# A pipelined attention, feed-forward and grid-update kernel: setup steps placed elsewhere, and two steps of gelu's stage in another order

### What does this kernel compute?

```python
scale, shift = split(silu(sin_emb(timestep)) @ W_ada + b_ada)
x = _ln(src) * (1.0 + scale) + shift
q, k, v = x @ Wq + bq, x @ Wk + bk, x @ Wv + bv          # 16 heads of 16
scores = q @ k.T / 4 + attention_bias                    # 16 x 256 x 256 an item
probs = softmax(where(src_mask, -inf, scores))
x = x + ((probs @ v) @ Wo + bo)
h = _ln(x) * g2 + beta2
x = x + (_gelu2(h @ W1 + b1) @ W2 + b2)                  # _gelu2(y) = y * sigmoid(1.702 y)
# then one step on the 256 x 256 grid f = x, central differences with one-sided edges
df = -(grad(A0*f, 1) + grad(A1*f, 2)) + 0.5 * (grad2(B0*f, 1) + grad2(B1*f, 2)
      + grad(grad(B2*f, 2), 1) + grad(grad(B2*f, 1), 2))
out = maximum(f + df * dt, 0)
```

### Which lines change?

In every item: GpSimd adds b2 in slot 31 instead of 28, which is behind its last low halves in slot 30, and ScalarE writes gelu's last high half in slot 27 instead of 28, where q and k are evacuated. In the setup: the folded bias is computed at the end of TensorE's prologue; the second half of the first item's q and k is split into a part of xT that is not in use yet, so that this split doesn't wait for the first scatter; the next item's source is loaded earlier; the grids and stencils are loaded in the second item, the stencils into u1 and u2; the edge coefficients are computed in slots 12 to 15 of the second item; the grid coefficients are computed there by GpSimd in slots 16 to 19, and the stencils are copied by ScalarE in slots 25 and 27.

```diff
-AT_POOL = {"power1": 0, "mask": 18, "power2": 15, "x2b": 28, "one_plus_tanh": [20, 24, 26, 27],
+AT_POOL = {"power1": 0, "mask": 18, "power2": 15, "x2b": 31, "one_plus_tanh": [20, 24, 26, 27],
-          "tanh": [17, 19, 22, 25], "gelu high": [20, 22, 25, 28], "relu": 25}
+          "tanh": [17, 19, 22, 25], "gelu high": [20, 22, 25, 27], "relu": 25}
-        sten_raw = (x2, x2b)
+        sten_raw = (u1, u2)
+        qk_first = xT[:, 1]
...
# SyncE, prologue
                 load_weight(4)
+                sp.wait_ge(s_xn, 2)
+                load_src(1)
                 sp.wait_ge(s_zero, 3)
                 sp.wait_ge(s_qhl, 1)
                 scatter(sp, 0, (0,))
                 sp.wait_ge(s_cur, 1)
                 load_bias(0, 1)
-                sp.wait_ge(s_xn, 2)
-                load_src(1)
                 load_weight(3)
                 sp.wait_ge(s_qhl, 2)
-                scatter(sp, 1, (0, 1))
+                scatter(sp, 1, (0, 1), from_=qk_first)
# SyncE, body
-                            if i == 0:
-                                (load_w2, load_grids)[gr - 2]()
+                            if i == 0 and gr == 2:
+                                load_w2()
+                            if i == 1 and gr == 2:
+                                sp.wait_ge(s_w2, len(w2_raw))
+                                load_grids()
# GpSimd, body, second item only
+            def grid_coefficients(h):
+                if h == 16:
+                    pool.wait_ge(s_edge, 1)
+                    link(pool.tensor_scalar(gA0, gA0, -2.0, 1.0, ALU.mult, ALU.mult))
+                    link(pool.tensor_tensor(gL, gC, gR, ALU.add))
+                if h == 17:
+                    pool.wait_ge(s_grid, 2)
+                    link(pool.tensor_tensor(gR, gC, gR, ALU.subtract))
+                    link(pool.tensor_scalar(gL, gL, 0.5, 1.0, ALU.mult, ALU.mult))
+                if h == 19:
+                    pool.wait_ge(s_grid, 4)
+                    link(pool.tensor_scalar(gR, gR, 0.5, 1.0, ALU.mult, ALU.mult))
+                    link(pool.tensor_scalar(gC, gC, -1.0, 1.0, ALU.mult, ALU.mult))
+                    pool.wait_ge(s_grid, 6)
# TensorE, prologue and body
                 qk_product(0, 0, 1, M0)
+                folded_bias()
...
-                    if zero and h == 5:
-                        folded_bias()
# ScalarE, body: from the first item to the second
-                if h == 25:
-                    act.wait_ge(ld_g, 16 * 7)
-                if h in (25, 27):
-                    act.activation(sten_w[:, (h - 25) // 2], sten_raw[(h - 25) // 2][:], ACT.Copy)
+                    if i == 1:
+                        stencil_setup(h)
# VectorE
             def x_split(i, par):
                 dve.wait_ge(s_xTf, (i + 1) * 2)
+                if i == 1:
+                    dve.wait_ge(scat[1], scattered(1, 0))
...
             def qk_split(i, c):
                 dve.wait_ge(s_qkf, i * 4 + 2 * c + 2)
-                if c == 1:
-                    dve.wait_ge(scat[0], (i + 1) * (16 * 4 * PARTS))
-                elif not (i == 0):
-                    dve.wait_ge(scat[1], i * (16 * 4 * PARTS))
+                into = qk_first if i == 0 and c == 1 else qk
+                if c == 1 and not (i == 0):
+                    dve.wait_ge(scat[0], scattered(0, i))
+                elif c == 0 and not (i == 0):
+                    dve.wait_ge(scat[1], scattered(1, i - 1))
+                    if i == 1:
+                        dve.wait_ge(scat[0], scattered(0, 0))
...
-                if h == 24:
-                    dve.wait_ge(ld_g, 16 * 7)
-                if h in (26, 27):
-                    edge_coefficients(h - 26)
-                if h == 28:
-                    grid_coefficients()
+            def grid_setup(h):
+                if h == 12:
+                    dve.wait_ge(ld_g, 16 * 7)
+                if h in (12, 13, 14, 15):
+                    edge_coefficients((h - 12) // 2, h % 2)
+                if h == 15:
+                    dve.sem_inc(s_edge, 1)
```

More of the change, by code:

```diff
@@ L198, in build @@
         s_v = sem("s_v"); s_vev = sem("s_vev")
-        s_pad = sem("s_pad"); s_mneg = sem("s_mneg")
+        s_edge = sem("s_edge"); s_grid = sem("s_grid"); s_pad = sem("s_pad"); s_mneg = sem("s_mneg")
         s_u2h = sem("s_u2h"); s_u2l = sem("s_u2l"); s_u1l = sem("s_u1l")
@@ L227, in run, with scattered, scatter @@
             tail(2 * (B // 2) - 1)
-        def scatter(eng, c, halves):
+        qk_first = xT[:, 1]
+        def scattered(c, i):
+            return (i + 1) * (16 * 4 * PARTS)
+        def scatter(eng, c, halves, from_=qk):
             for s in halves:
@@ L235, in scatter @@
                         into = Qs[rows, 4 * c:4 * c + 4, :] if w == 0 else Ks[rows, 8 * c + s:8 * c + 8:2, :]
-                        eng.dma_start(into.bitcast(F32), qk[64 * s:64 * s + 64, high_low[r], w, :].bitcast(F32))\
+                        eng.dma_start(into.bitcast(F32), from_[64 * s:64 * s + 64, high_low[r], w, :].bitcast(F32))\
                            .then_inc(scat[c], 16)
@@ L418, in prologue, with link @@
                 mask_values(0, 0)
+            def grid_coefficients(h):
+                def link(ins):
+                    ins.then_inc(s_grid, 1)
+                if h == 16:
[11 more added lines that the diff above has]
+                    pool.wait_ge(s_grid, 6)
             def body(j, par, att, nxt, post, sten):
@@ L432, in body @@
                                            w2_hl[:, 0, 2 * q:2 * q + 2].bitcast(F32), ALU.subtract).then_inc(s_w2, 1)
+                    if i == 1:
+                        grid_coefficients(h)
                     if nxt and h == AT_POOL["power1"]:
@@ L547, in scores @@
                 if n % 8 == 0:
-                    pe.wait_ge(scat[n // 8], (i + 1) * (16 * 4 * PARTS))
+                    pe.wait_ge(scat[n // 8], scattered(n // 8, i))
                 if n == 0:
@@ L605, in prologue @@
                 qk_product(0, 0, 1, M0)
+                folded_bias()
             def folded_bias():
+                pe.wait_ge(s_cur, 1)
                 pe.wait_ge(ld_w[4], 16)
@@ L843, in qk_evac, with stencil_setup @@
                 act.activation(qkf[:, 1], M[:, 1], ident_f, bias=bqk[:, c, 1:2]).then_inc(s_qkf, 1)
+            def stencil_setup(h):
+                if h == 25:
+                    act.wait_ge(ld_g, 16 * 7)
+                if h in (25, 27):
+                    act.activation(sten_w[:, (h - 25) // 2], sten_raw[(h - 25) // 2][:], ACT.Copy)
             def rest_of_setup(h):
@@ L1033, in qk_split @@
                 dve.wait_ge(s_qkf, i * 4 + 2 * c + 2)
-                if c == 1:
-                    dve.wait_ge(scat[0], (i + 1) * (16 * 4 * PARTS))
-                elif not (i == 0):
-                    dve.wait_ge(scat[1], i * (16 * 4 * PARTS))
-                dve.tensor_copy(qk[:, 0], qkf[:]).then_inc(s_qhi, 1)
+                into = qk_first if i == 0 and c == 1 else qk
[3 more added lines that the diff above has]
+                    dve.wait_ge(scat[1], scattered(1, i - 1))
+                    if i == 1:
+                        dve.wait_ge(scat[0], scattered(0, 0))
+                dve.tensor_copy(into[:, 0], qkf[:]).then_inc(s_qhi, 1)
                 dve.wait_ge(s_qhi, i * 2 + c + 1)
-                dve.tensor_tensor(qk[:, 1], qkf[:], qk[:, 0].bitcast(F32), ALU.subtract).then_inc(s_qhl, 1)
+                dve.tensor_tensor(into[:, 1], qkf[:], into[:, 0].bitcast(F32), ALU.subtract).then_inc(s_qhl, 1)
             def probs_evac(i, n):
@@ L1107, in prologue, with edge_coefficients @@
                 qk_split(0, 1)
-            def edge_coefficients(end):
+            def edge_coefficients(end, part):
                 sg = 1.0 if end == 0 else -1.0
-                for k, (cb, ca, c2_) in enumerate(((1.0, 1.5, -3.0), (-2.5, -2.0, 4.0), (2.0, 0.5, -1.0), (-0.5, 0.0, 0.0))):
+                for k, (cb, ca, c2_) in tuple(enumerate(((1.0, 1.5, -3.0), (-2.5, -2.0, 4.0), (2.0, 0.5, -1.0),
+                                                         (-0.5, 0.0, 0.0))))[2 * part:2 * part + 2]:
                     o, k = (k, k) if end == 0 else (S - 1 - k, 3 - k)
@@ L1117, in edge_coefficients @@
                     link(dve.tensor_scalar(edge[:, :, 2 + end, k:k + 1], gB2[:, :, o:o + 1], sg * c2_, None, ALU.mult))
[L1119 to L1125, removed]
             def rest_of_setup(h):
@@ L1175, in body @@
                         rest_of_setup(h)
+                    if i == 1:
+                        grid_setup(h)
                     if nxt and h == AT_DVE["norm1"]:
```

### What does the profiler show before the change?

The page is one execution under the profiler, slowest core; times in us unless marked ns, Lnnn a source line. Parts: engine busy times, 40 slices in busy tenths (PEclk is TensorE's granted clock), DMA queues, the critical chain, the costliest instruction groups (busy, mean ns, idle before and its releaser), DMA issues.

```text
span 1385.8 us, 34682 instructions
## 1 busy us (share of the span) xinstructions
PE 1315.1 (95%) x11184; PEld 1165.7 (84%) x11184; DVE 1089.7 (79%) x3799; ACT 1087.3 (78%) x3250; POOL 856.8 (62%) x981
## 2 busy tenths in 40 slices
PE   3879999999999999999999999999999999999986
PEld 3768888888888888888888888888888888888875
DVE  5578778888877778887888887788888778888758
ACT  2768888877888877888887788888778888778863
POOL 1206667666666766666776666676666667666653
PEclk8889999999999999999999999999999999999997
DMA  7765554465555456555446565545656554555510
GB/s 189 185 150 160 166 161 141 142 167 150 185 153 166 139 144 169 157 176 151 145 140 167 151 182 154 169 131 153 168 153 186 151 157 128 164 165 163 164 51 16
DMA packets 231108, 211.69 MB, mean 153 GB/s; under 512 B 29552, under 2 KB 230416, under 8 KB 230928
## 3 DMA queue, kind: packets, MB, share of 16 engines
q1 hardware_dynamic: 230448, 209.08, 52.9%
q10 hardware_dynamic: 480, 0.39, 0.2%
HBM read 150.68 MB, written 8.39 MB: 115 GB/s over the span
## 4 chain that ended last, share of the span: by engine, by line
PE 38%; DVE 22%; POOL 17%; issue 12%; ACT 9%; DMA 1%; ACTq 0%; SPq 0%; POOLq 0%; DVEq 0%
PE M L523 20%; POOL g_hl L453 8%; PE pT L566 6%; DVE bias L1165 6%; PE pS L554 3%; POOL x2b L446 3%; PE pS L556 3%; ACT Pb L898 3%; POOL th L450 3%; PE pCtx L584 2%; DVE qk L1040 2%; ACT th L939 2%; POOL rs L402 2%; DVE th L1227 2%; ACT xn L817 2%
## 5 line engine op out<-in xcount | busy, mean ns | idle before, releaser
L898 ACT ACTIVATE Pb<-bias,nmax 128x256 f32<-128x256 f32 x1024 | 510.8, 503 | 116.6 <-DVE nmax L1165 116.0
L1165 DVE CUSTOM_DVE_ANT_0 bias<-pS,bias 128x256 f32<-128x256 f32 x1024 | 389.7, 418 | 84.4 <-PE pS L556 76.8
L566 PE MATMUL pT<-ident,Pb 128*128 128x128 f32 x2048 | 309.9, 274 | 8.7 <-ACT PT L870 4.0
L556 PE MATMUL pS<-Ks,Qs 128*128 128x256 f32 x1024 | 304.1, 379 | 0.0
L566 PEld LDWEIGHTS pT<-ident,Pb 128*128 128x128 f32 x2048 | 237.4, 141 | 11.3 <-ACT Pb L898 6.1
L556 PEld LDWEIGHTS pS<-Ks,Qs 128*128 128x128 f32 x1024 | 198.8, 194 | 17.5
L554 PE MATMUL pS<-mneg,ident_b 128*128 128x512 bf16 x512 | 197.9, 387 | 9.8 <-DMA Ks<-qk 7.8
L870 ACT ACTIVATE PT<-pT 128x512 f32<-128x512 f32 x352 | 205.5, 584 | 0.0
L523 PE MATMUL M<-w_hl,g_hl 128*128 128x256 f32 x1488 | 195.5, 283 | 10.4 <-POOL g_hl L453 10.4
L523 PE MATMUL M<-hT,w_hl 128*128 128x256 f32 x1512 | 201.5, 283 | 2.5 <-DVE hT L1330 1.9
L898 ACT ACTIVATION_READ_ACCUMULATOR Pb<-bias,nmax 128x1 f32 x1024 | 196.2, 192 | 0.0
(11 more groups left out here) (222 smaller groups left out, 2362.6 us busy)
## 6 DMA issues: line engine op xcount, KB each, us to landing
bias<-fside SPq DMA_DIRECT2D x256, 512.0 KB, 4.9
Qs<-qk SPq DMA_DIRECT2D x381, 64.0 KB, 2.8
Ks<-qk SPq DMA_DIRECT2D x381, 64.0 KB, 2.8
src<-x SPq DMA_DIRECT2D x32, 256.0 KB, 5.4
out<-u SPq DMA_DIRECT2D x31, 256.0 KB, 5.2
mask_w<-mask SPq DMA_DIRECT2D x32, 64.0 KB, 4.6
PT<-W SPq DMA_DIRECT2D x1, 1024.0 KB, 8.9
grids<-B_grid SPq DMA_DIRECT2D x3, 256.0 KB, 5.8
```

Of the source, the lines that this page charges most:

```text
L556: last = mm(pS[n % 2][:, t, :], Qs[:, hd // 2, t * P:(t + 1) * P], Ks[:, hd, :], start=False, stop=(t == NT - 1))
L566: last = nc.tensor.transpose(pT[n % 2][:, k, t * P:(t + 1) * P], Pb[:, n % P_RING, t, k * P:(k + 1) * P], ident[:])
L898: act.activation(Pb[:, n % P_RING, t], bias[:, n // GROUP % 2, n % GROUP, t], ACT.Exp, scale=-1.0, bias=nmax[:, n, t:t + 1], accum_out=sum ...
L1165: dve.tensor_tensor_reduce(out=bias[:, n // GROUP % 2, n % GROUP, t], in0=pS[n % 2][:, t], in1=bias[:, n // GROUP % 2, n % GROUP, t], scal ...
```

### What were the times without the change?

| | |
|---|---|
| time, median of 3 | 1386.85 us (1386.28 to 1388.95) |
| the profiled execution: time, span | 1387.62 us, 1385.8 us |
| busy: PE, PEld | 1315.1 us (95%), 1165.7 us (84%) |
| busy: DVE, ACT | 1089.7 us (79%), 1087.3 us (78%) |
| busy: POOL | 856.8 us (62%) |
| granted clock of TensorE, 0 to 30, 30 to 70, 70 to 110 us | 0.93, 0.79, 0.87 |
| PE busy, 30 to 70, 70 to 110, 110 to 150 us | 31.92, 33.12, 39.48 us |

### What did the forecast say?

From the second item on TensorE was taken to bound the kernel. 1386.85 us less 9.7 us from the items and 9 us net from the setup (18.7 - 4.8 - 5) gave 1368 us, range 1360 to 1377 us.

### Did it help?

Run time went down by 1.3%.

The changed kernel takes 1369.27 us (1368.27 to 1369.58), the kernel before on the same chips 1387.23 us: a ratio of 0.9873, 95% interval 0.9853 to 0.9893, so 18 us faster.

A forecast was written before the change was run, and what follows sets the result against it.

The forecast's parts named there:

- The step that named this wait: Steady items, TensorE: its wait for g_hl, ended by GpSimd's last low half of gelu, goes away with the change.
- The step that sized it: Steady items: TensorE's wait for g_hl is 0.35 us each, 9.7 us over 28 items, all of it won.
- The step that held the addition of b2 for part of that wait's cause: Steady items, GpSimd: the 1.45 us addition of b2 ahead of gelu's last low half helps make it late.
- The step on the first item: First item: folded bias 6.62 us, waiting for stencils and grids 7.34 us, edge coefficients 4.76 us; together 18.7 us leave.
- The step on the second item: Second item: 4.8 us of edge coefficients on VectorE's norm path and an estimated 5 us wait for grids come back.
- The rival outcome of the forecast: Second item: late grids stop VectorE 15 us or more, items' gain becomes another wait; about 1388 us (within 0.2%: chance 0.05).

### Why the predicted time was right, and both of its terms wrong

The forecast was 1368 us and the measured time 1369.27 us, 18 us below the kernel before. The forecast built this from two equal halves, 9.7 us from the steady items and 9 us from the setup. Both sizes missed, by about as much, in opposite directions: the steady items gave 18.6 us and the setup nothing. That the sum came out within 1.3 us is luck.

**The main cause of the gain** is one number: gelu's last high half written by ScalarE in slot 27 instead of 28. With that alone the kernel took 1367.46 us, a ratio of 0.9862 (0.9833 to 0.9891). Before, the high half stood in ScalarE's order behind two exponentials and the evacuation of q and k; in the item looked at it was ready at 526.11 us, GpSimd's low half ended at 527.46 us, and only then could TensorE load the weights of the second feed-forward product.

**The step that named this wait** was right, and so was its release: TensorE's wait for the last low half of gelu was to vanish, and the changed kernel's page shows no idle time ahead of the second feed-forward product on the matmuls (0.0) and 0.4 us on the weight loads, against 10.4 and 17.9 us before. The last low half ended 1.25 us before TensorE's weight loads began.

**The step that sized it** failed: it took 0.35 us an item, 9.7 us in sum, from the matmuls' waits. An item became 0.64 us shorter, 18.6 us over 29 items. The end of a matmul in the trace is modelled and lies behind the point at which the next could start: in the item looked at the matmuls of the scores are shown until 526.73 us, and the transposes behind them began at 526.57 us. The four transposes before the wait are shown until 527.17 us, and the wait from there is 0.34 us; the weight loads' record of the same wait, also ended at 527.51 us, is 0.58 us:

```profile
526.47 0.46 PEld L566 LDWEIGHTS pT<-ident,Pb 128*128 128x128 f32 x4
526.57 0.60 PE L566 MATMUL pT<-ident,Pb 128*128 128x128 f32 x4
...
527.51 2.07 PEld L523 LDWEIGHTS M<-w_hl,g_hl 128*128 128x128 f32 x17 [0.58 <-POOL g_hl L453]
527.51 2.15 PE L523 MATMUL M<-w_hl,g_hl 128*128 128x256 f32 x16 [0.34 <-POOL g_hl L453]
```

In the whole kernel before, the weight loads waited 17.5 us for the low half, close to the 18.6 us gained. The Trainium skill, in "Perfetto Trace Analysis", section "Tensor Engine Instruction (MATMUL, LD_WEIGHTS)", says that this profiler estimates a matmul's end and doesn't observe the array draining; this trace agrees, with 0.34 us shown where 0.58 us stood on the weight loads and 0.64 us was won.

**The step that held the addition of b2 for part of that wait's cause** was wrong. The addition lay on the chain of waits (3% of the span), but with it alone moved behind the low halves, to slot 31, the kernel took 1386.74 us, a ratio of 1.0007 (0.9991 to 1.0023): GpSimd's wait for the high half grew from 1.05 to 2.43 us.

**The step on the first item** summed pieces of the chain of waits and came out too large. The forecast took 18.7 us out of it: 6.62 us of folded bias, 7.34 us of waiting for stencils and grids, and 4.76 us of edge coefficients. The second item's first reciprocal moved by 10.4 us, from 80.3 to 69.9 us. One piece was misread and one left out. The 7.34 us are the flight of the last transfer; VectorE stood still for it for 4.45 us. And the grid coefficients, 3.2 us of VectorE on the same chain, left the first item too and were not in the sum. In the kernel before, 30 to 68 us (total, times, longest) and the chain (start, us):

```profile
DVE bias L1165 <- DMA x2b<-stencils: 4.5, 1, 4.5
...
74.09 0.35 DVE grids L1120
...
76.84 0.44 DVE grids L1125
```

With both put right the sum would still be 19.0 us. The rest is that other chains lay just beneath. The folded bias did move into TensorE's wait for the scatter of q and k, which went from 7.8 to 1.1 us. But instead of it the norm of the next item and its way through VectorE, GpSimd and ScalarE (32.74 to 36.52 us) come onto the chain, and instead of the grids the transfer of the second item's first bias:

```profile
32.74 0.76 DVE stat L1047 x2
33.52 0.26 DVE mv L1052 x2
...
34.40 0.73 POOL rs L411
...
35.94 0.58 ACT xn L847
...
63.03 6.04 DMA bias<-fside
```

These are rows of the changed kernel's chain. The evacuation of v moved from 46.88 to 41.91 us, 5.0 of the 6.6 us; from there to the reciprocal another 5.4 us were won of the 12.4 us that VectorE had spent on the wait, the edges and the grid coefficients. The kernel before reached that reciprocal at 80.3 us in its own profile, and three others with the same old setup at 75.8 to 77.4 us, so that the lead is 5.9 to 10.4 us.

**The step on the second item** said that 9.8 us would come back: 4.8 us of edge work on VectorE's way to the norm and 5 us of waiting for the grids. By the two profiles 10.9 us did, but in other shares. Only 1.2 us of the edge work, the six operations of slot 12, stood ahead of the norm. VectorE waited 7.3 us: 4.8 us until the last grid landed, about what the forecast put down, and 2.5 us more for the two stencils, which only ScalarE reads but which count on the same semaphore. The slots between request and use pass quickly there: 4.7 us from the bias request at 78.38 us to slot 12 at 83.05 us, while the last transfer, asked for at 83.11 us, took 7.2 us to land. Since the norm stood behind it in VectorE's order, TensorE stood for 11.3 us, 9.1 us more than the 2.2 us of the kernel before, and its next 24 matmuls took 1.3 us longer at the lower clock: together 10.4 of the 10.9 us. With the grids asked for in the first item, and the stencils on a semaphore of their own, the kernel took 1363.28 us, 6 us less than with the full change: that wait is the main part of what the second item gave back. With the edge work moved to slots 28 to 31 and the grid coefficients to the third item the time stayed at 1369.67 us: the 9 us won at the norm came back as 8.2 us of new waits of TensorE (for 3.6 us of them the cause is argued), so the work itself also costs where an engine that feeds TensorE does it.

**In sum**, the new setup alone took 1388.97 us, a ratio of 1.0020 (1.0010 to 1.0031), and the two order changes alone, of b2 and of gelu's high half, 1367.22 us, 0.9855 (0.9826 to 0.9883). The rival outcome of the forecast, grids so late that they eat the setup's gain, did come in its first half, with a wait of 7.3 us and not of 15 us; the second half, that the items' gain would turn into another wait, did not.

With the grids there in time TensorE still waited 3.9 us for the normed x. Of these, 2.2 us stand in the kernel before as well and in the run with the edge work late; the other 1.7 us come with the edge work of slot 12. What stays open is what each moved piece of the first item is worth, since no run moves one of them alone, and how the 6 us divide between earlier grids and the semaphore shared with the stencils.

### What carries over to other kernels?

Size a wait of TensorE by the idle time of its weight loads as well as by that of its matmuls: where both rows showed this wait, the matmuls' had 10.4 us, the weight loads' 17.5 us, and 18.6 us were won. A wait that the weight loads' row alone shows is another matter: in the kernel before it has 22.6 us of waits for VectorE's row maxima (`nmax`) between 200 and 1340 us, of which the matmuls' row shows none and for which no run shows a price. Where two operations lie in a row on the chain of waits, ask which one the next step would still wait for with the other gone: the later of two inputs, here ScalarE's high half, decides, and freeing the engine that waits for it gave nothing. Pieces of a chain can't be added up as a gain until the chains beneath them are known, and a load that is moved to a later stage needs its time to landing (7.2 us here) counted in the microseconds of the slots it has there, not in slots. An engine that waits on a semaphore shared by several loads waits for the last of them, also where it doesn't read it: 2.5 us here.

### What did the runs show of the hardware?

A small operation of VectorE can take as long as the GpSimd operation that it meets. In the kernel with the edge work in slots 28 to 31 a tensor_scalar on 128x2 elements, 0.17 us elsewhere, began at 107.53 us and took 1.27 us, until GpSimd's subtraction of 107.50 us was over at 108.78 us; the next two took 0.65 and 0.64 us beside GpSimd's addition of b2. The Trainium skill, in "SBUF — State Buffer", section "Who interferes with whom", calls the port pair that the two engines share an exclusive lock, held for the whole instruction; this trace agrees, with an end at 108.80 us against 108.78 us.

TensorE's granted clock in the changed kernel was 1.00 from 76 to 85.6 us, before its wait of 11.3 us, and 0.50, the lower level of 1.2 GHz, from 96.8 to 102 us behind it; the 24 matmuls of q, k and the first feed-forward product took 4.14 us there, against 2.82 us at 1.00 in the kernel before, 1.3 us more. The length of the wait alone doesn't decide this: with the edge work late TensorE stood for only 2.19 us at the same place, as in the kernel before, and yet the clock was 0.50 from 90 to 92 us and the same matmuls took 4.05 us. What made the clock fall in one kernel and not in the other no run shows.
